# Layer 2 of a four-layer graph network: the newest tile's sum and maximum go ahead of the evacuation of the tile two steps back

## The chip, the cores and the metric

The kernel runs on the 8 cores of one Trainium2 chip, one graph on each core, with no traffic between them. A core has five engines with a queue of instructions each: PE (matrix products), DVE (vector work), ACT (activation functions), POOL (the general engine) and SP (here only for transfers). Each engine takes its own instructions in order, and they wait for each other by semaphores. The metric is the device time of one execution, in microseconds, set by the slowest core.

## What is computed

A graph has 1024 nodes with 128 features (x) and a 1024 x 1024 matrix of edge types (adj). Each of four layers is a residual step: normalise the rows, cut off at zero, apply a graph layer, add to x. The change touches layer 2, an attention layer whose scores are a sum of a row term and a column term:

```python
h = jnp.maximum(_layernorm(x, axis=-1), 0.0)
Wh = jnp.einsum('bnd,de->bne', h, W)
s_i = Wh @ a_src
s_j = Wh @ a_dst
e = jax.nn.leaky_relu(s_i[:, :, None] + s_j[:, None, :], negative_slope=0.2)
e = jnp.where(adj == 0, -jnp.inf, e)
attention = jax.nn.softmax(e, axis=-1)
x = x + jnp.einsum('bij,bjd->bid', attention, Wh)
```

Layers 0 and 3 are attention layers of other kinds, layer 1 is a mean over neighbours. A second pass over all edge types stands in the program behind a branch, for inputs that hold more than the types 0 and 1; the profiled execution does not take it.

## The kernel before

A core holds its whole graph on chip. The 1024 rows are 8 tiles of 128 rows (R = 8). All engines are programmed from one list of events, `order`, written out by hand: each engine walks through the list and issues what is its own part of an event. So the list sets the order on every engine, and an event that means nothing to an engine leaves its queue as it is.

In layer 2 the list comes from `tile_loop`, with the steps that `LOOPS["2"]` names. In step s each entry `(name, d)` is put down for tile s - d, and the letters A to D are places where other work is slipped in (`beside`). For a tile t, with g = 8 + t, the events mean:

- `front0`: on POOL, z = s_j + mask of tile t (L574; for tile 0 DVE does it); on ACT the ramp, 4 x relu(s_j + s_i), for a whole row of 1024 into two PSUM banks, `scores` (L1002). Two pairs of banks take turns.
- `front1`: on DVE only, the sum z + ramp with its row maximum in one instruction (L1306, whose second row in the profile is the read of the maximum), then the negated maximum as bias for the exponential (L1069).
- `exp`: on ACT, the exponential with its row sum, into `probs` (L1032). Two buffers.
- `turn`: on PE eight transposes of 128 x 128 into two PSUM banks, `turned` (L831), four into each; then the evacuation: DVE copies the first bank to `pT` (L1354), ACT the second (L1042). DVE also takes the reciprocal of the row sum (L1365).
- `out`: on PE eight products pT x Wh into the bank `out_ps` (L869), for the last tile into `spare`. Each product or transpose of 32-bit data is two passes in the counts of the profile for L869, and one for L831.
- `add`: on DVE, x = x + product x reciprocal (L1374).

There is one pair of banks for the turned tiles. The transposes into the first bank wait for DVE's copy of the tile before, those into the second for ACT's, by this line in the turn event of PE:

```python
if g >= 1:
    wait_pT(pe, g - 1, hf)
```

Ahead of the loop PE multiplies the identity with itself as filler (`warm`, L601), 8 and 4 times in steps 0 and 1 of layer 2; also at the very start of the program.

Of the kernel before, what the change touches and what calls it, by code (L numbers as in the profile page):

```python
# [15 lines left out]
B, N, D, P = 8, 1024, 128, 128  # L16
# [67 lines left out]
def order_of(all_types):  # L84
# [102 lines left out]

LOOPS = {
    "0": (("add", 4), ("turn", 2), ("exp", 1), "A", ("front0", 0), "B", ("front1", 0), "C", ("out", 3), "D"),
    "2": (("add", 4), ("front0", 0), "A", ("exp", 1), ("turn", 2), "B", ("front1", 0), "C", ("out", 3), "D"),  # L190
    "3": (("relu", 1), ("add", 5), ("front1", 2), ("turn", 3), ("exp", 2), "A", ("out", 4), ("front0", 0)),
    "3, all types": (("add", 4), ("front0", 0), ("front1", 0), ("turn", 2), ("exp", 1), ("out", 3)),
}
# [1263 lines left out]
```

## Time and profile before

| | us |
|---|---|
| timed executions, three | 152.16, 152.31, 150.61 (median 152.16) |
| profiled execution, its own time | 151.01 |
| its span on the slowest core, core 3 | 149.2 |
| spans of the eight cores | 147.2 to 149.2 |
| busy in the span, core 3: PE, DVE, ACT, POOL | 131.8, 118.7, 110.8, 66.3 |

The span runs from the first instruction of a core to its last; the profiled execution's own time holds 1.8 us beside it. The clock that PE was granted, as a mean over the span, is 0.994 to 1.000 of its full speed on the eight cores. Layer 2's loop of tiles lies between about 81 and 109 us of the span. PE's busy time counts overlapping instructions once; the ends of its instructions are modelled.

### The profile page before, as it was taken

What the parts mean: (1) busy time and instruction counts of PE and PEld (TensorE: products, weight loads), DVE (VectorE), ACT (ScalarE), POOL (GpSimd) and SP (SyncE); (2) the same over time, 40 slices, a digit from 0 to 9 for tenths busy, and PEclk for the clock granted to TensorE, in tenths of its full rate; (3) what the DMA queues carried; (4) which work ended last, traced back from release to release, by engine and by line L of the source; (5) the groups of instructions that cost most, each with busy time, mean ns of one, the idle gap of its engine ahead of it and who ended that gap; (6) DMA issues with size and microseconds to landing.
All of it is one profiled execution on the core that took longest, in us unless ns stands there. A gap on an engine that the chain in (4) does not pass through costs nothing.

```text
span 149.2 us, 3507 instructions; the slowest of 8 cores (147.2 to 149.2 us)
## 1 busy us (share of the span) xinstructions
PE 131.8 (88%) x1259; PEld 107.2 (72%) x1259; DVE 118.7 (80%) x359; ACT 110.8 (74%) x210; POOL 66.3 (44%) x79
## 2 busy tenths in 40 slices
PE   5879998999979989889978879999989789999780
PEld 5754674567657679589967769999984467777780
DVE  0868898998898997847998999999586589878850
ACT  3066779789893777888858999996856997887720
POOL 1695093996000005332751999901456275651000
PEclk9999999999999999999999999999999999999999
DMA  4789992000000000000000000000000000002021
GB/s 125 154 174 138 138 154 55 0 7 0 0 0 0 4 0 0 9 0 4 0 0 0 4 0 2 0 7 0 0 0 4 0 0 0 4 0 70 2 59 25
DMA packets 3748, 4.26 MB, mean 29 GB/s; under 512 B 272, under 2 KB 2448, under 8 KB 3728
## 3 DMA queue, kind: packets, MB, share of 16 engines
q0 software_dynamic: 1152, 2.10, 10.0%
q1 hardware_dynamic: 2576, 1.90, 4.9%
q8 instruction: 11, 0.18, 0.5%
q14 instruction: 9, 0.07, 0.2%
HBM read 5.57 MB, written 0.52 MB: 41 GB/s over the span
## 4 chain that ended last, share of the span: by engine, by line
PE 62%; DVE 14%; ACT 9%; issue 7%; DMA 4%; POOL 1%; SPq 1%; ACTq 0%; DVEq 0%
PE turned L831 11%; PE out_ps L869 8%; PE scores L460 4%; DMA w_early<-in_early 4%; PE scores L462 4%; PE scores L461 4%; PE out_ps L460 3%; PE out_ps L461 3%; PE out_ps L462 3%; ACT probs L1032 3%; DVE scores L1255 2%; PE scores L815 1%; PE scores L812 1%; PE scores L811 1%; DVE stats L1131 1%
## 5 line engine op out<-in xcount | busy, mean ns | idle before, releaser
L831 PE MATMUL turned<-ident,probs 128*128 128x128 f32 x192 | 25.4, 275 | 4.5 <-ACT probs L1032 3.4
L1032 ACT ACTIVATE probs<-z,exp_bias 128x1024 f32<-128x1024 f32 x24 | 27.6, 1152 | 0.0
L831 PEld LDWEIGHTS turned<-ident,probs 128*128 128x128 f32 x192 | 21.2, 141 | 7.4 <-ACT probs L1032 6.3
L509 POOL TENSOR_TENSOR rstd<-var_eps,minus_half 128x2 f32<-128x2 f32 (+1 forms) x11 | 9.4, 857 | 36.2 <-DVE minus_mean L1138 36.0
L1360 DVE TENSOR_TENSOR pT<-turned,pT 128x512 f16<-128x512 f32 x32 | 20.5, 683 | 3.7 <-ACT pT L1048 3.6
L1048 ACT ACTIVATE pT<-turned 128x512 f16<-128x512 f32 x32 | 17.4, 598 | 3.9 <-PE turned L831 3.9
L460 PE MATMUL out_ps<-val_hi,pT 128*128 128x128 f16 x112 | 19.5, 219 | 0.5 <-DVE xs L1374 0.5
L461 PE MATMUL out_ps<-val_lo,pT 128*128 128x128 f16 x112 | 19.5, 219 | 0.0
L462 PE MATMUL out_ps<-val_hi,pT 128*128 128x128 f16 x112 | 19.5, 219 | 0.0
L574 POOL TENSOR_TENSOR z<-s_j,minus 128x1024 f32<-128x1024 f32 x7 | 15.2, 2215 | 3.2 <-ACT s_j L974 3.2
L983 ACT ACTIVATE probs<-scores 128x512 f32<-128x512 f32 x16 | 9.6, 598 | 8.1 <-DVE scores L1255 8.0
L580 POOL TENSOR_TENSOR z<-z,minus 128x1024 f32<-128x1024 f32 x5 | 10.7, 2131 | 9.6 <-ACT z L1009 9.6
L601 PE MATMUL out_ps<-ident 128*128 128x128 f32 x94 | 13.1, 302 | 1.6 <-POOL ident L499 1.6
L869 PE MATMUL out_ps<-whv,pT 128*128 128x128 f32 x112 | 13.6, 274 | 0.0
L601 PEld LDWEIGHTS out_ps<-ident 128*128 128x128 f32 x94 | 12.5, 217 | 1.6 <-POOL ident L499 1.6
L1255 DVE COPY_PREDICATED scores<-code,scores 128x512 f32<-128x512 int16 x16 | 11.0, 688 | 2.6 <-PE scores L462 1.7
L869 PEld LDWEIGHTS out_ps<-whv,pT 128*128 128x128 f32 x112 | 13.1, 192 | 0.0
L925 ACT ACTIVATE hn<-xs,norm_bias,rstd 128x128 f32<-128x128 f32 x19 | 8.0, 485 | 6.0 <-POOL norm_bias L516 6.0
L460 PE MATMUL scores<-dst_hi,src_hi 128*128 128x512 f16 x28 | 10.6, 379 | 2.0 <-DVE src_lo L1187 1.3
L460 PEld LDWEIGHTS out_ps<-val_hi,pT 128*128 128x128 f16 x112 | 10.9, 98 | 1.4 <-issue 0.7
L461 PEld LDWEIGHTS out_ps<-val_lo,pT 128*128 128x128 f16 x112 | 11.0, 98 | 0.5
L1079 DVE CUSTOM_DVE_ANT_0 z<-scores,probs 128x512 f32<-128x512 f32 x16 | 11.0, 688 | 0.4
(264 smaller groups left out, 335.1 us busy)
## 6 DMA issues: line engine op xcount, KB each, us to landing
code<-in_adj POOLq DMA_DIRECT2D x8, 256.0 KB, 8.8
xs<-in_x SPq DMA_DIRECT2D x2, 256.0 KB, 3.8
w_later<-in_later SPq DMA_DIRECT2D x1, 384.0 KB, 7.7
w_early<-in_early SPq DMA_DIRECT2D x1, 256.0 KB, 6.2
out_x<-xs SPq DMA_DIRECT2D x1, 256.0 KB, 2.4
w_early<-in_early SPq DMA_DIRECT2D x1, 195.5 KB, 6.2
out_x<-xs SPq DMA_DIRECT2D x1, 128.0 KB, 3.4
out_x<-xs SPq DMA_DIRECT2D x2, 64.0 KB, 2.7
```

Source lines behind the costliest of these rows:

```text
L460: nc.tensor.matmul(psum, lhs[0], rhs[0], start=start, stop=False)
L461: nc.tensor.matmul(psum, lhs[0], rhs[1], start=False, stop=False)
L462: return nc.tensor.matmul(psum, lhs[1], rhs[0], start=False, stop=stop)
L574: nc.gpsimd.tensor_tensor(z[:, g % Z, :], s_j[:, :], minus[:, t, :], ALU.add).then_inc(z_ready, 1)
L601: nc.tensor.matmul(bank[:, 0:P], ident[:, :], ident[:, :], start=True, stop=True)
L831: mm = nc.tensor.transpose(turned[:, hf, j * P:(j + 1) * P], probs[:, g % 2, c * P:(c + 1) * P], ident[:, :])
L869: mm = nc.tensor.matmul(to, pT_whole(g)[:, c, :], whv[:, c, 0:D], start=c == 0, stop=c == R - 1)
L1032: nc.scalar.activation(probs[:, g % 2, :], z[:, g % Z, :], ACT.Exp, bias=exp_bias[:, g % 2:g % 2 + 1], accum_out=row_sum[:, g % 4:g % 4 + ...
L1048: nc.scalar.activation(pT_hi[:, g % 2, 4 * hf:4 * hf + 4, :], turned[:, hf, :].rearrange("p (j i) -> p j i", i=P), ACT.Copy).then_inc(pT_h ...
L1079: nc.vector.tensor_tensor_reduce(z[:, g % Z, ks], scores[:, 2 * hf, :], probs[:, g % 2, ks], 0.2, LOWEST, ALU.add, ALU.max, top[:, g % 2, ...
L1255: nc.vector.copy_predicated(base, mask, scores[:, 2 * hf + 1, :]).then_inc(picked, 1)
L1360: nc.vector.tensor_tensor(pT_lo[:, g % 2, 4 * hf:4 * hf + 4, :], turned[:, hf, :].rearrange("p (j i) -> p j i", i=P), pT_hi[:, g % 2, 4 * ...
```

## The change

One entry of one tuple moves: in layer 2's steps `("turn", 2)` stands behind `("front1", 0)` and the place C, ahead of `("out", 3)`, where it stood behind `("exp", 1)`.

```diff
 LOOPS = {
     "0": (("add", 4), ("turn", 2), ("exp", 1), "A", ("front0", 0), "B", ("front1", 0), "C", ("out", 3), "D"),
-    "2": (("add", 4), ("front0", 0), "A", ("exp", 1), ("turn", 2), "B", ("front1", 0), "C", ("out", 3), "D"),
+    "2": (("add", 4), ("front0", 0), "A", ("exp", 1), "B", ("front1", 0), "C", ("turn", 2), ("out", 3), "D"),
```

On PE, ACT, POOL and SP the order of instructions stays word for word the same, since `front1` of layer 2 has a part on DVE alone. On DVE it changes in steps 2 to 7.

On DVE, from the sum of tile 1 on (steps 1 and 2), before: `row_max` is the maximum's read, `exp_bias` the bias, `pT` the evacuated tile, `row_inv` the reciprocal.

```order
L1306 ISA z,row_max<-z,scores 128x1024
L1306 ISA row_max 128x1
L1069 TENSOR_SCALAR exp_bias<-row_max 128x1
L1354 COPY pT<-turned 128x512
L1365 RECIPROCAL row_inv<-row_sum 128x1
L1306 ISA z,row_max<-z,scores 128x1024
L1306 ISA row_max 128x1
L1069 TENSOR_SCALAR exp_bias<-row_max 128x1
```

The same place on DVE now:

```order
L1306 ISA z,row_max<-z,scores 128x1024
L1306 ISA row_max 128x1
L1069 TENSOR_SCALAR exp_bias<-row_max 128x1
L1306 ISA z,row_max<-z,scores 128x1024
L1306 ISA row_max 128x1
L1069 TENSOR_SCALAR exp_bias<-row_max 128x1
L1354 COPY pT<-turned 128x512
L1365 RECIPROCAL row_inv<-row_sum 128x1
```

The copy of tile 0 and its reciprocal stand behind the sum and the bias of tile 2, which they were ahead of.

On DVE, a step with all its parts, from the addition of tile 0 on (step 4), before: `xs` is x.

```order
L1374 SCALAR_TENSOR_TENSOR xs<-out_ps,row_inv,xs 128x128
L1354 COPY pT<-turned 128x512
L1365 RECIPROCAL row_inv<-row_sum 128x1
L1306 ISA z,row_max<-z,scores 128x1024
L1306 ISA row_max 128x1
L1069 TENSOR_SCALAR exp_bias<-row_max 128x1
```

The same step on DVE now:

```order
L1374 SCALAR_TENSOR_TENSOR xs<-out_ps,row_inv,xs 128x128
L1306 ISA z,row_max<-z,scores 128x1024
L1306 ISA row_max 128x1
L1069 TENSOR_SCALAR exp_bias<-row_max 128x1
L1354 COPY pT<-turned 128x512
L1365 RECIPROCAL row_inv<-row_sum 128x1
```

Here the copy of tile 2 and its reciprocal moved behind the sum and the bias of tile 4; the addition stays first.

## Rows read from the trace of the kernel before

**Rows 1.** Chain that ended last, core 3: start us, us, engine, tile, line.
```profile
88.88 1.79 PE out_ps L869 x16
...
104.84 1.79 PE out_ps L869 x16
106.63 1.80 PE spare L869 x16
108.45 0.36 DVE xs L1374
```

**Rows 2.** Two windows, core 3: busy us of PE, PEld, DVE, ACT, POOL, clock, DMA.
```profile
90.67:106.63 15.96, 15.96 (x146) 15.95 (x145) 14.33 (x47) 14.16 (x25) 7.82 (x6) 1.00 0.01 2
84.84:88.80 3.96, 2.15 (x17) 1.85 (x18) 3.80 (x10) 3.96 (x7) 3.96 (x3) 1.00 0.00 0
```

**Rows 3.** Timeline of PE, core 3: start us, us, idle before and its releaser in brackets.
```profile
81.94 2.90 PE L601 MATMUL out_ps<-ident 128*128 128x128 f32 x24
85.58 1.09 PE L831 MATMUL turned<-ident,probs 128*128 128x128 f32 x8 [0.74 <-ACT probs L1032]
87.75 1.14 PE L831 MATMUL turned<-ident,probs 128*128 128x128 f32 x8 [1.08 <-ACT probs L1032]
```

**Rows 4.** Timeline of ACT, core 3: start us, us.
```profile
85.43 1.10 ACT L1002 ACTIVATE scores<-s_j,whv 128x1024 f32<-128x1024 f32 x1
87.51 0.19 ACT L1032 ACTIVATION_READ_ACCUMULATOR probs<-z,exp_bias 128x1 f32 x1
...
96.03 1.11 ACT L1002 ACTIVATE scores<-s_j,whv 128x1024 f32<-128x1024 f32 x1
98.20 0.58 ACT L1042 ACTIVATE pT<-turned 128x512 f32<-128x512 f32 x1
98.68 1.11 ACT L1002 ACTIVATE scores<-s_j,whv 128x1024 f32<-128x1024 f32 x1
```

**Rows 5.** Timeline of DVE, core 3, steps 1 and 2.
```profile
84.92 1.21 DVE L1306 CUSTOM_DVE_ANT_0 z<-z,scores 128x1024 f32<-128x1024 f32 x1
...
86.17 0.15 DVE L1069 TENSOR_SCALAR exp_bias<-row_max 128x1 f32<-128x1 f32 x1
86.27 0.69 DVE L1354 COPY pT<-turned 128x512 f32<-128x512 f32 x1
...
86.95 1.20 DVE L1306 CUSTOM_DVE_ANT_0 z<-z,scores 128x1024 f32<-128x1024 f32 x1
```

**Rows 6.** Timeline of POOL, core 3: the rows of tiles 2 and 3.
```profile
84.16 4.23 POOL L574 TENSOR_TENSOR z<-s_j,minus 128x1024 f32<-128x1024 f32 x2
```

**Rows 7.** Timeline of DVE, core 3, step 6.
```profile
96.03 0.35 DVE L1374 SCALAR_TENSOR_TENSOR xs<-out_ps,row_inv,xs 128x128 f32<-128x128 f32 x1
96.46 0.69 DVE L1354 COPY pT<-turned 128x512 f32<-128x512 f32 x1
...
97.31 1.22 DVE L1306 CUSTOM_DVE_ANT_0 z<-z,scores 128x1024 f32<-128x1024 f32 x1
...
98.57 0.15 DVE L1069 TENSOR_SCALAR exp_bias<-row_max 128x1 f32<-128x1 f32 x1
```

**Rows 8.** Timeline of PE on core 7: its last matmuls.
```profile
144.34 0.61 PE L861 MATMUL spare<-val_hi,pT 128*128 128x128 f16 x8
```

**Rows 9.** Two windows at the end of core 7, columns as in rows 2.
```profile
143.16:147.12 3.96, 1.79 (x33) 1.62 (x29) 1.29 (x5) 0.00 (x0) 0.00 (x0) 1.00 0.18 50
147.10:147.20 0.10, 0.00 (x0) 0.00 (x0) 0.00 (x0) 0.00 (x0) 0.00 (x0) 0.60 0.00 0
```

**Rows 10.** PE's groups, core 3, at 3 to 4.5 and 82 to 84.8: busy, mean ns.
```profile
L601 PE MATMUL out_ps<-ident 128*128 128x128 f32 x9 | 2.1, 421 | 0.0
L601 PE MATMUL out_ps<-ident 128*128 128x128 f32 x24 | 2.9, 277 | 0.0
```

**Rows 11.** Timeline of PE at the opening, core 1, then core 6.
```profile
1.56 5.00 PE L601 MATMUL out_ps<-ident 128*128 128x128 f32 x30 [1.56 <-POOL ident L499]
1.56 6.55 PE L601 MATMUL out_ps<-ident 128*128 128x128 f32 x30 [1.56 <-POOL ident L499]
```

## Prediction

> **What bounds the kernel now.** I read the chain of waits first, then each engine's instructions in order of time through layer 2. Times are on core 3, the slowest, from the start of its span. A tile's round on PE is its eight transposes ("turn") and the eight products of the tile before it ("out"). In the chain [rows 1] turn(1) is followed by out(0) at 88.88, and so on to out(7), whose end at 108.45 releases the last addition. Between rounds there is nothing: from 90.67 to 106.63 PE is busy 15.96 us of 15.96 [rows 2], six rounds of 2.66 us. Nor do these rounds hide waits: the 16 passes of out(6), 1.79 us from 104.84 to 106.63, take as long as those of out(7), 1.82 us, which have no transposes ahead of them. So once turn(1) has started, layer 2 is a fixed stretch of PE work, and a change can act in three ways only: it moves the start of turn(1), it opens gaps between rounds, or it changes PE's clock.
>
> Ahead of the loop PE runs 24 filler passes until 84.84, turn(0) from 85.58 to 86.67, and then stands idle for 1.08 us [rows 3]. Turn(1) starts when the exponential of tile 1 is there: ACT reads its sum until 87.70, PE goes at 87.75, so a hand-over costs 0.05 us [rows 3, 4].
>
> **The change, part by part.** No instruction is added or removed, and PE, ACT, POOL and SP keep their order. Only DVE's moves: from step 2 to step 7 the copy of the first half of the turned tile, with its reciprocal, goes behind the sum with maximum (L1306) and the bias (L1069) of the newest tile. DVE takes its instructions in order, so each copy now also waits for what that sum waits for: ACT's ramp (L1002) and POOL's masked row (L574). Who waits for the copy: the next turn, which overwrites the bank that it reads, and behind that turn in PE's queue everything else.
>
> *Step 2, the first copy.* Before, copy(0) ran from 86.27, as soon as the bias of tile 1 was out, to 86.96 [rows 5], 0.8 us ahead of turn(1). Now the sum of tile 2 is first. Its inputs: the ramp ends at 85.43 + 1.10 = 86.53 [rows 4]; POOL's row at about 86.3, half of two rows of 4.23 us from 84.16 [rows 6]. A sum starts 0.17 us after the ramp (96.03 + 1.11 = 97.14, sum at 97.31) [rows 4, 7], so here at 86.70. From a sum's start to its bias is 1.25 us (84.92 to 86.17), from the bias to the copy 0.10, the copy 0.69 [rows 5]: 86.70 + 1.25 + 0.10 + 0.69 = 88.74, and with the hand-over turn(1) starts at 88.79. That is 1.04 us later, say 1.05. The bounds: a sum that starts as soon as the bias is out, at about 86.3, gives 0.65; one that starts no earlier than it did, at 86.95, gives 1.3. I take 1.05, from the wait that the loop itself shows.
>
> *Steps 3 to 7, the other copies.* If each copy were late by as much, six rounds would be lost, so I went through the loop. What makes it cheap is that ACT is not behind PE: it has no idle time here, its period (one ramp at 96.03, the next at 98.68) is 2.65 us, and its copy of a second half starts at 98.20 [rows 4], although the turn that it needs ended near 96.86 (88.88 and three rounds). It keeps its place while PE moves 1.05 us back, which leaves it 0.3 us. From step 4 on the ramp is then done before DVE wants it, and the sum starts straight behind the addition. DVE's own cycle against PE: addition 0.04 after out ends, 0.43 to the next instruction, 1.26 from sum to bias, 0.10, copy 0.69 [rows 5, 7], hand-over 0.05: 2.57 us from one turn to the next, under PE's 2.66. So the other copies cost nothing, with a cover of 0.09 us. If a hand-over is 0.17 instead of 0.05, it is 2.69, and four rounds lose 0.03 each: 0.1 us. The same for ACT's loop: half a turn, copy, ramp, sum, copy come to 4.8 us over two rounds of 5.32.
>
> Only the exponential of the last tile can come to wait for its bias, a fraction of a microsecond, and PE needs it more than a round later. Steps 8 to 10 have no sum, and their order is as before. The work behind out(7) hangs on its addition at 108.45 [rows 1] and moves as a whole.
>
> *PE's clock.* The gap before turn(1) grows from 1.08 to 2.12 us, and with the 0.74 before turn(0) PE is idle 2.86 of the 3.96 us from 84.84 to 88.80, where before it was busy 2.15 of them, at a granted clock of 1.00 [rows 2]. Does the clock survive that? No row of this loop shows it; the end of the program does. On core 7 the last matmul ends at 144.95 [rows 8], and the granted clock of the slice from 147.10 on is 0.60 [rows 9]: between full and half, so it fell 2.17 us after that matmul, though PE had been busy 1.79 us of the last 3.96 [rows 9]. The new stretch is sparser. On other cores the fall came later after the end, so it is not the same on each; but there are eight cores, and the slowest counts.
>
> The Trainium skill (TensorE: Matmul & The Clock Gate, What's actually happening) says that idleness gates this clock to half and sustained work releases it, with only these two levels. The end of this trace agrees with it. By that rule a fall here would halve PE's pace right behind turn(1); without a fall the sum stays at its first term.
>
> The price of a spell at the lower level: in the opening, filler passes take 421 ns each where those before the loop take 277 [rows 10], and 30 of them last 5.00 us on core 1 and 6.55 on core 6 [rows 11], against 2.90 x 30/24 = 3.6 us at the pace of the loop [rows 3]: 1.4 to 2.9 us lost until the pace is full. In the loop a part of the spell lies in the gap itself, so I go by the low end and take 1.6. PE has no slack, so all of it shows.
>
> **The sum.** 1.05 + 0 + 1.6 = 2.65 us on the span. The profiled execution took 151.01 us around its span of 149.2, the three timed ones 152.16, 152.31 and 150.61; the mean of the four is 151.5, and I put the sum on that: 154.2 us (153.7 by the profiled execution alone).
>
> **The rivals.**
> *The clock stays* on the cores that set the time. For it: the slices of the loop show 1.00 everywhere before, the longest single gap stays at 2.12 us, just under the 2.17 of core 7, and a fall on a core that is early (spans run from 147.2 to 149.2) costs little. Against it: core 7's fall after a busier stretch. Then only the first copy counts: 151.5 + 1.05 = 152.6 us.
> *DVE becomes the bound, or the spell is long.* One mechanism: PE at half pace for as long as the opening's slowest core, 2.9 us, with the first copy: 151.5 + 1.05 + 2.9 = 155.5 us, 2.6% slower. It decides if the lower level holds into the third round. A DVE cycle over 2.66 us would add to it only 0.1 to 0.4 us.
> *Not slower.* PE would have to make up for the late start: if its rounds were really paced by ACT (period 2.65, no idle) and were shorter by themselves, 1.05 us over seven rounds asks for 2.51 us a round. Against it is out(7), as slow as out(6) without anything to wait for. A second way: the sum of tile 2 finds its inputs early and the exponentials run ahead; but ACT has no idle time to run into. 151.5 us.
>
> **How the numbers follow.** First copy and one short spell, 154.2 us: 0.52. Clock stays, 152.6: 0.28. Long spell, 155.5: 0.14. Not slower, 151.5: 0.04; the rest is unforeseen. The runs before scatter by 1.1%, so each case has some 0.8 us to either side; 152.2 to 155.7 us leaves out half of the lowest cases and the top of the long spell, 2 in 10. A measurement of this kernel tells about 2% from no change, which is 3.0 us: the first case crosses it one time in four, the long spell four times in five: slower 0.25, faster 0.02, the same 0.73.
>
> **What would show it.** In the changed kernel: copy(0) behind the sum of tile 2, ending near 88.7; turn(1) released by DVE's copy, not by the exponential, 3.2 us after turn(0) started instead of 2.17; ACT without idle time before its copies; rounds of 2.66 us from the place where the clock is full, and up to twice that before; a granted clock of 0.5 on several cores in the slice behind turn(1), which lowers their means from 1.000 to some 0.98. It is wrong if the gap ahead of turn(1) stays near 1.1 us, if every round grows, or if all cores keep 1.000 and the span grows by 1 us only, which is the first rival.

## The result, and the profile after

The changed kernel takes 154.25 us in the median (153.51 to 154.48), the kernel before 152.16; the ratio is 1.0158, with a 95% interval of 1.0108 to 1.0209. So it is slower, by 1.1 to 2.1%; whether by 2% is not settled. The profiled execution took 154.25 us itself, around a span of 152.4. A few executions below ran with one die slower than the other (two of them took 168 us); they stay out of the ratios and of the counts of executions.

The first view is the list of cores of the changed kernel: span, and the mean clock that PE was granted.

```profile
core 0: 150.4 us, clock 1.000
core 1: 152.4 us, clock 0.978
core 2: 149.9 us, clock 0.988
core 3: 150.3 us, clock 0.995
core 4: 152.4 us, clock 0.985
core 5: 151.6 us, clock 0.987
core 6: 150.6 us, clock 0.989
core 7: 151.3 us, clock 0.984
```

Before, all stood at 0.994 to 1.000. Six cores are now under 0.99, and the rows from here on are of core 1, which lost most, and of core 3, which kept its clock in the loop. First core 1: the chain that ended last, in order of time, which answers to [rows 1], with start us, us, what.

```profile
86.69 0.11 DVE z L1306
86.79 1.04 issue
...
88.03 0.70 DVE pT L1354
88.73 0.14 issue
88.87 1.94 PE turned L831 x8
90.81 3.41 PE out_ps L869 x16
94.22 1.22 PE turned L831 x8
95.44 1.79 PE out_ps L869 x16
97.23 0.88 PE turned L831 x8
98.10 1.78 PE out_ps L869 x16
...
103.43 1.79 PE out_ps L869 x16
105.22 0.07 issue
105.29 1.06 PE turned L831 x8
```

The chain now comes to PE through DVE: sum of tile 2, copy(0), turn(1). Then turn(1) takes 1.94 us and out(0) 3.41; from turn(3), at 97.23, on a turn adds 0.88 us to the chain and an out 1.78 or 1.79. The last two rows are a second, small gap, ahead of turn(6).

PE's timeline on the same core, which answers to [rows 3], shows what PE waited for.

```profile
85.56 1.09 PE L831 MATMUL turned<-ident,probs 128*128 128x128 f32 x8 [0.74 <-ACT probs L1032]
88.87 1.94 PE L831 MATMUL turned<-ident,probs 128*128 128x128 f32 x8 [2.21 <-DVE pT L1354]
```

PE's idle time ahead of turn(1) is 2.21 us instead of 1.08, and its releaser is DVE's copy instead of the exponential. DVE on core 1, which answers to [rows 5]:

```profile
86.17 0.15 DVE L1069 TENSOR_SCALAR exp_bias<-row_max 128x1 f32<-128x1 f32 x1
86.69 1.22 DVE L1306 CUSTOM_DVE_ANT_0 z<-z,scores 128x1024 f32<-128x1024 f32 x1 [0.36 <-ACT scores L1002]
...
87.95 0.15 DVE L1069 TENSOR_SCALAR exp_bias<-row_max 128x1 f32<-128x1 f32 x1
88.03 0.69 DVE L1354 COPY pT<-turned 128x512 f32<-128x512 f32 x1
```

The sum of tile 2 stands ahead of the copy and waits 0.36 us for ACT's ramp. The copy starts at 88.03, not at 86.27 as on core 3 before; the two can be compared, since turn(0) starts at 85.56 here and at 85.58 there.

Two windows of core 1 and then one of core 0, columns as in [rows 2]; the number behind the five busy times is the granted clock.

```profile
88.00:94.00 6.00, 5.13 (x24) 5.17 (x25) 2.86 (x8) 5.09 (x8) 6.00 (x4) 0.50 0.00 0
95.00:99.00 4.00, 4.00 (x39) 4.00 (x37) 3.28 (x10) 3.46 (x6) 1.73 (x1) 1.00 0.01 2
```

```profile
88.00:94.00 6.00, 5.07 (x46) 5.11 (x47) 5.06 (x13) 6.00 (x10) 6.00 (x4) 1.00 0.00 1
```

In the same six microseconds PE was busy as long on both cores, but it worked on 24 passes on core 1 at 0.50, which is 1.2 GHz, and 46 on core 0 at 1.00. That pair is the cleanest reading of the case: equal busy time, half the work. On cores 2, 4, 5, 6 and 7 the clock stood at 0.50 for 3.4 us, on core 1 for 6.8 us. It fell between 0.9 us ahead of turn(1) (core 1) and 0.6 us behind its start (cores 4 and 5).

The second gap, on DVE of core 3, steps 6 and 7, answers to [rows 7]:

```profile
97.42 0.35 DVE L1374 SCALAR_TENSOR_TENSOR xs<-out_ps,row_inv,xs 128x128 f32<-128x128 f32 x1 [0.31 <-PE out_ps L869]
97.69 1.21 DVE L1306 CUSTOM_DVE_ANT_0 z<-z,scores 128x1024 f32<-128x1024 f32 x1
...
100.08 0.35 DVE L1374 SCALAR_TENSOR_TENSOR xs<-out_ps,row_inv,xs 128x128 f32<-128x128 f32 x1 [0.30 <-PE out_ps L869]
100.66 1.22 DVE L1306 CUSTOM_DVE_ANT_0 z<-z,scores 128x1024 f32<-128x1024 f32 x1 [0.23 <-issue]
```

In step 6 the sum follows the addition after 0.27 us; in step 7 after 0.58, and the profile names nothing that it waited for. It is so on all eight cores (0.17 to 0.23 us of "issue" ahead of the sum of tile 7).

ACT's ramp of step 6 on the same core, which answers to [rows 4]:

```profile
96.35 1.11 ACT L1002 ACTIVATE scores<-s_j,whv 128x1024 f32<-128x1024 f32 x1
```

It starts 10.45 us after turn(0), which starts at 85.90 on this core now; before, 96.03 was 10.45 us after turn(0) too. So ACT kept its place while PE moved back, and the sum at 97.69 does not wait for it.

From the starts of turn(0), turn(1) and of the last addition, the loop breaks up as follows (us). With the stretch from turn(0) to turn(1) as the first round, the sixth runs from turn(5) to turn(6).

| | turn(0) to turn(1) | sixth round | turn(1) to last addition |
|---|---|---|---|
| before, all cores | 2.17 to 2.18 | 2.66 to 2.67 | 20.70 to 20.71 |
| after, cores 0 and 3 | 3.30 to 3.31 | 2.96 | 20.97 |
| after, cores 2, 4 to 7 | 3.30 to 3.31 | 2.89 to 2.90 | 22.37 to 22.55 |
| after, core 1 | 3.31 | 2.90 | 23.76 |

So each core pays 1.13 us ahead of turn(1). Behind it cores 0 and 3 pay 0.26 more: 0.30 in the sixth round and 0.03 in the one behind it, less 0.08 in the round behind turn(1), which is 2.68 instead of 2.76. Those whose clock fell pay 1.4 to 1.6 on top, core 1 2.8.

### The profile page after: what moved, and what is told of

Its sections match the earlier page's. It is cut to its first block, busy times and chain, and to the rows that moved or that the text cites. A ratio compares the mean times of both kernels' runs of the same rounds, so it can differ in the third digit from the quotient of the medians.

```text
span 152.4 us, 3507 instructions; the slowest of 8 cores (149.9 to 152.4 us)
## 1 busy us (share of the span) xinstructions
PE 135.2 (89%) x1259; PEld 110.5 (72%) x1259; DVE 118.4 (78%) x359; ACT 111.0 (73%) x210; POOL 66.3 (43%) x79
## 4 chain that ended last, share of the span: by engine, by line
PE 62%; DVE 16%; ACT 9%; issue 7%; DMA 2%; POOL 2%; DVEq 0%; ACTq 0%; POOLq 0%
PE turned L831 11%; PE out_ps L869 9%; PE scores L460 4%; PE scores L462 4%; PE scores L461 4%; PE out_ps L460 3%; PE out_ps L462 3%; PE out_ps L461 3%; ACT probs L1032 2%; DVE stats L1131 2%; DMA xs<-in_x 2%; DVE scores L1255 2%; PE scores L815 1%; PE scores L811 1%; PE scores L812 1%
## 5 line engine op out<-in xcount | busy, mean ns | idle before, releaser
L831 PE MATMUL turned<-ident,probs 128*128 128x128 f32 x192 | 26.7, 284 | 5.8 <-ACT probs L1032 2.3
L831 PEld LDWEIGHTS turned<-ident,probs 128*128 128x128 f32 x192 | 22.3, 146 | 8.7 <-ACT probs L1032 5.0
L869 PE MATMUL out_ps<-whv,pT 128*128 128x128 f32 x112 | 15.3, 295 | 0.0
L869 PEld LDWEIGHTS out_ps<-whv,pT 128*128 128x128 f32 x112 | 14.7, 212 | 0.0
```

Of the source, the lines that this page charges most:

```text
L831: mm = nc.tensor.transpose(turned[:, hf, j * P:(j + 1) * P], probs[:, g % 2, c * P:(c + 1) * P], ident[:, :])
L869: mm = nc.tensor.matmul(to, pT_whole(g)[:, c, :], whv[:, c, 0:D], start=c == 0, stop=c == R - 1)
```

## The experiments

The theory: (a) the first copy that goes behind a sum holds up PE once, since ACT keeps its place while PE moves back; (b) the longer gap lets PE's clock fall on most cores; (c) a third, small loss sits at the sum of tile 7, of unknown cause. Rivals: every late copy costs a round; the clock falls for a reason that has nothing to do with the gap; the pause in step 7 belongs to that tile's data.

**The first copy early again.** The changed order, except in step 2.

```diff
-    order += tile_loop(LOOPS["2"], 2, R, beside)
+    loop, first = tile_loop(LOOPS["2"], 2, R, beside), ("turn", 2, 0, R)
+    loop.remove(first)
+    loop.insert(loop.index(("front1", 2, 2, R + 2)), first)
+    order += loop
```

> The changed order in steps 3 to 7, the old order in step 2: copy(0) again ahead of the sum of tile 2. Theory (a late copy is paid once, in the step where the order first changes, because ACT keeps its place while PE moves back): turn(1) 2.17 us after turn(0) as before; copy(1) now behind the sum of tile 3, done near 91.4, so the round behind turn(1) grows from 2.76 to about 3.65; the other rounds 2.66, the sixth up to 0.3 more; granted clock 1.00 in the loop on all cores, since PE is busy 2.9 us between the two gaps. 0.9 to 1.2 us over before, ratio 1.006 to 1.008. Rival 1 (all the loss hangs on the first copy alone): ratio 1.000 to 1.002, round 2.76. Rival 2 (every late copy costs its own round): all six rounds above 3 us, 2 us or more over before.

Measured: 152.9 us, ratio 1.0072 (1.0039 to 1.0105). PE's timeline on core 3:

```profile
87.46 1.14 PE L831 MATMUL turned<-ident,probs 128*128 128x128 f32 x8 [1.08 <-ACT probs L1032]
88.44 1.95 PE L869 MATMUL out_ps<-whv,pT 128*128 128x128 f32 x16
91.24 1.06 PE L831 MATMUL turned<-ident,probs 128*128 128x128 f32 x8 [0.86 <-DVE pT L1354]
```

Turn(1) is back at the exponential, and the wait for DVE's copy has moved to turn(2). The round behind turn(1) is 3.78 us, 0.13 over what was expected, the next ones 2.66 to 2.69, the sixth 2.90 to 2.97. So the loss is neither tied to tile 0 (rival 1) nor paid per tile (rival 2): it is paid where the new order begins. One thing missed: on core 4 the clock fell, though PE was at work between its two gaps, and in 10 of 11 executions one or two cores have a mean under 0.993. The third experiment shows that the order of before has such cores too. For the same reason the ratio says little here, though it lies where it was expected: the loop of the cores that kept their clock is 1.39 us longer than before.

**Only the first copy late.** The order of before, with copy(0) alone behind the sum and bias of tile 2; `LOOPS` is the old one.

```diff
-    order += tile_loop(LOOPS["2"], 2, R, beside)
+    loop, first = tile_loop(LOOPS["2"], 2, R, beside), ("turn", 2, 0, R)
+    loop.remove(first)
+    loop.insert(loop.index(("front1", 2, 2, R + 2)) + 1, first)
+    order += loop
```

> The old order, with only copy(0) and its reciprocal moved behind the sum and bias of tile 2. Theory (the first late copy makes the gap, and the gap lets PE's clock fall): turn(1) 3.3 us after turn(0); clock at 0.50 behind it on most of the cores, for about as long as in the changed kernel (3.4 us); rounds 2.66 from there, the sixth without the 0.25 us that it grew by in the changed kernel; 1.9 us or a little more over before, ratio 1.012 to 1.016. Rival (the fall of the clock comes from the changed rounds behind it): clock 1.00 and ratio 1.007.

Measured: 154.41 us, ratio 1.0164 (1.0109 to 1.0218): all of the change's loss, by one moved copy. Turn(1) comes 3.30 us after turn(0), the sixth round is 2.66 to 2.67 on every core, and the clock fell on seven of eight cores, for 3.4 us on six and 6.8 on one. PE on core 0:

```profile
88.56 1.51 PE L831 MATMUL turned<-ident,probs 128*128 128x128 f32 x8 [2.21 <-DVE pT L1354]
89.87 3.18 PE L869 MATMUL out_ps<-whv,pT 128*128 128x128 f32 x16
92.89 1.04 PE L831 MATMUL turned<-ident,probs 128*128 128x128 f32 x8
```

The rival falls: the rounds behind are of the old order, and the clock falls all the same.

**Filler in the gap.** The changed kernel with PE kept at work between turn(0) and turn(1).

```diff
-(1, "C"): [("warm", 4, (2,) + g2, OUT)],
+(1, "C"): [("warm", 4, (2,) + g2, OUT)], (2, "D"): [("warm", 8, (2,) + g2, OUT)],
```

> The changed kernel with eight more filler products of PE (16 passes, about 1.75 us) between turn(0) and turn(1), into the bank where filler went before. They compute nothing that is used. Theory (the fall of the clock is due to PE's idle stretch): turn(1) still released by DVE's copy, 3.3 us after turn(0); clock 1.00 through the loop on all eight cores; the sixth round still 0.25 us long; 1.4 us over before, ratio 1.008 to 1.010, against 1.016 of the changed kernel. Rival (the clock falls for another reason, with the load or the program's length): cores at 0.50 behind turn(1), ratio 1.016.

Measured: 152.3 us, ratio 1.0033 (1.0003 to 1.0062). PE on core 3:

```profile
85.44 1.09 PE L831 MATMUL turned<-ident,probs 128*128 128x128 f32 x8 [0.74 <-ACT probs L1032]
86.37 1.95 PE L601 MATMUL out_ps<-ident 128*128 128x128 f32 x16
88.75 1.06 PE L831 MATMUL turned<-ident,probs 128*128 128x128 f32 x8 [0.42 <-DVE pT L1354]
```

Turn(1) is as late as in the changed kernel, 3.31 us after turn(0), and every core shows 1.00 in the loop; in none of 12 executions did a core's mean fall under 0.993. So PE's idle gap is the cause of the fall, and by the medians 1.95 us of the changed kernel's time hang on it. But the ratio missed: 1.0033, not 1.008, although the loop of each core is 1.39 us longer than before. That sent me to the kernel before: of its 28 executions in that comparison, 23 had one to four cores under a mean clock of 0.993, with a median of 152.2 us; the five without any have 150.9. The profiled execution of before, at 151.01 us with all cores from 0.994, is like the five; the median is not.

**Less filler, old order.** The kernel before without the four filler products of step 1.

```diff
-(0, "D"): [("warm", 8, (2,) + g2, OUT)], (1, "C"): [("warm", 4, (2,) + g2, OUT)],
+(0, "D"): [("warm", 8, (2,) + g2, OUT)],
```

> The kernel before, DVE's order untouched, without the four filler products (eight passes, 0.87 us) of step 1: PE idle for about 1.6 us ahead of turn(0) and 1.08 us behind it, 2.7 us of 3.8. Theory (a sparse stretch of PE is enough for the fall): turn(1) still 2.17 us after turn(0), released by the exponential; clock at 0.50 near turn(1) on some or most cores; those lose 1.2 to 1.7 us there; ratio 1.005 to 1.011. Rival (only a single idle time as long as 2.2 us does it): clock 1.00, ratio 1.000.

Measured: 152.31 us, ratio 1.0037 (1.0001 to 1.0072), under what was expected, for the reason just given. In its profiled execution five cores show the fall, with turn(1) 2.17 us after turn(0) as before: the round behind turn(1) is 4.12 to 4.40 us instead of 2.76. PE on core 0:

```profile
86.00 1.09 PE L831 MATMUL turned<-ident,probs 128*128 128x128 f32 x8 [1.63 <-ACT probs L1032]
88.17 1.97 PE L831 MATMUL turned<-ident,probs 128*128 128x128 f32 x8 [1.08 <-ACT probs L1032]
```

Nothing waits for DVE here, and turn(1) takes 1.97 us. No single gap is over 1.63 us, so the rival with one long idle time falls. Its other twelve executions have two to six cores under a mean of 0.993 each, so the profiled one is no exception.

**The pause in step 7.** The version with the filler, and one clearing of a small tile more at the start of DVE's program, where it waits for data.

```diff
-                        settled(nc.vector.memset(seen[:, :], 0.0))
+                        [settled(nc.vector.memset(seen[:, :], 0.0)) for _ in range(2)]
```

> The changed kernel with the filler in the gap, and one more clearing of a small DVE tile at the start of the program, where DVE waits for its data. It computes nothing new and moves every later DVE instruction back by one place. In the changed kernel the sum of tile 7 starts 0.25 us late on every core with nothing to wait for. Theory (the pause belongs to a place in DVE's stream of instructions): it now falls on the instruction before that sum, the addition of tile 3, which has 0.3 us of idle time ahead of it: the sixth round is 2.66 to 2.75 us instead of 2.96; the others unchanged. Rival (the pause belongs to tile 7, for instance to an input that the profile does not show): sixth round 2.96, sum of tile 7 late as before. Time: 0.2 us under the version with the filler alone, 152.1.

Measured: 151.97 us, ratio 1.0007 (0.9969 to 1.0044). DVE on core 3, step 7:

```profile
99.82 0.35 DVE L1374 SCALAR_TENSOR_TENSOR xs<-out_ps,row_inv,xs 128x128 f32<-128x128 f32 x1 [0.30 <-PE out_ps L869]
100.09 1.21 DVE L1306 CUSTOM_DVE_ANT_0 z<-z,scores 128x1024 f32<-128x1024 f32 x1
```

The sum follows after 0.27 us, as in the other steps, and the sixth round is 2.66 to 2.67 us on all cores. The same instruction on the same data is no longer late when it stands one place further on, so the pause does not belong to tile 7 or to its input. The other runs fit: with the first copy early and with the filler alone as many DVE instructions stand ahead of this sum as in the changed kernel, and all their cores show the pause (0.17 to 0.24 us); in the orders of before more stand ahead, and none shows it. That it belongs to a place in DVE's program is thus likely, but it was not seen at its new place.

**Four more places.** The same with more clearings.

```diff
-                        settled(nc.vector.memset(seen[:, :], 0.0))
+                        [settled(nc.vector.memset(seen[:, :], 0.0)) for _ in range(5)]
```

> As the run before, with four more clearings instead of one. Theory (a place in the stream): the pause falls four instructions ahead of the sum of tile 7, on the bias of tile 6 or its neighbour, so that copy(4) comes 0.2 us late and the fifth round grows by 0.1 to 0.3 us, the sixth being 2.66 to 2.75. Rival (it belongs to tile 7): fifth round 2.66, sixth 2.96.

Measured, in one execution: 153.49 us, with one core whose clock fell at 9 us, in the opening, far ahead of the loop; so the time says nothing of the edit. All rounds behind turn(1) are 2.66 to 2.69 us, the fifth too, so this expectation missed in part: the pause left tile 7, but it can't be seen where I put it. What pauses is open.

**The kernel before with filler.** If the old order, too, loses its clock there, filler must help it.

```diff
-(1, "C"): [("warm", 4, (2,) + g2, OUT)],
+(1, "C"): [("warm", 4, (2,) + g2, OUT)], (2, "D"): [("warm", 4, (2,) + g2, OUT)],
```

> The kernel before, order untouched, with four filler products of PE (eight passes, 0.87 us) between turn(0) and turn(1). Theory (the kernel before, too, loses its clock there on some core in most executions: 23 of its 28 undisturbed ones had one to four cores under a mean clock of 0.993, at a median near 152.2 us, the five without 150.9): no core under 0.993, turn(1) still 2.17 us after turn(0), rounds 2.76 and 2.66: 150.8 to 151.1 us, ratio 0.990 to 0.994, ahead of both kernels. Rival 1 (those low clocks come from elsewhere, the end of the program for instance): ratio 1.000. Rival 2 (the filler delays turn(1)): turn(1) more than 2.2 us after turn(0), ratio 1.000 to 1.004.

Measured: 151.09 us, ratio 0.9951 (0.9918 to 0.9983), the fastest of all kernels here. PE on core 3:

```profile
86.22 1.09 PE L831 MATMUL turned<-ident,probs 128*128 128x128 f32 x8 [0.75 <-ACT probs L1032]
87.15 1.06 PE L601 MATMUL out_ps<-ident 128*128 128x128 f32 x8
88.40 1.14 PE L831 MATMUL turned<-ident,probs 128*128 128x128 f32 x8 [0.19 <-ACT probs L1032]
```

Turn(1) keeps its place, 2.18 us after turn(0), still released by the exponential. In 12 of 13 executions no core is under 0.993; in the thirteenth, the profiled one, the fall on core 2 lies at 11.2 to 14.7 us, far from the loop. The kernel before, run beside it, again had cores under 0.993 in 16 of 21 executions. No trace shows where these falls lie; that filler at this one place takes them away puts them here.

## Why the prediction was right, and where a step missed

The direction, the path and the likeliest case came out as forecast: a first copy behind the sum of tile 2, one late turn(1), and a clock that falls there. That the time agrees to 0.05 us (154.2 for 154.25) is luck, since every part of the sum was off and the errors cancelled. The experiments give a ladder: before with the clock held 151.09; the late copy 151.97; with the pause 152.30; with the fall of the clock 154.25. These are medians of different series of runs, in which the kernel before took 152.12 to 152.16. By the intervals of the ratios the step of the pause is not clear of the noise (1.0007 and 1.0033); its 0.30 us in the sixth round is. Against the sum, the base was 0.4 us too high and the first copy, in time, 0.2; the other copies' 0 was 0.3 too low and the clock's 1.6 was 0.35 too low.

- *Step 2, the first copy.* The mechanism is as put: on core 1 the sum starts at 86.69 (forecast 86.70), the copy ends at 88.72 (88.74). Turn(1) starts 0.15 us behind it, where I had taken 0.05 from ACT's hand-over; the term is 1.13 us instead of 1.05. Part of it comes back in the round behind turn(1), 2.68 instead of 2.76, so that the loop grows by 1.08 when nothing else happens (the version shifted by one place, 3.31 and 20.65 against 2.17 and 20.71). In time that is 0.9 us, 151.97 against 151.09.
- *Steps 3 to 7, "the other copies cost nothing".* It holds for the copies: rounds of 2.66 to 2.69, and the first experiment shows that the loss is paid once. ACT did keep its place, as its ramp of step 6 shows. DVE's cycle is shorter than I wrote, even with a hand-over of 0.15, since the sum follows the addition after 0.27 us and not 0.43. But the sixth round grew by 0.24 to 0.30, which this step did not have: 0.3 us in the ladder. The cause is the pause of DVE ahead of the sum of tile 7, which no trace of the old order shows; where the pause comes from stays open. It costs PE more than the 0.07 us that the chain of core 1 shows as a gap: the turn behind it adds 1.06 us to the chain instead of 0.88, since it no longer starts under the end of the products ahead.
- *PE's clock.* That it falls, on most cores and behind turn(1), is shown by the windows and by the filler; for the price I took 1.6 us from the opening, and single spells cost 1.40 to 1.58. The slowest core is another matter: core 1 was low for 6.8 us, up to 94.8 and so into the round of turn(2), and lost 2.8. That is the rival with the long spell (2.9), on one core; with core 4 it set the time. By the ladder the term is 1.95 us, between the two cases. The Trainium skill (TensorE: Matmul & The Clock Gate, What's actually happening) has two levels only for this clock, and the windows of the profiled executions agree: 1.00 and 0.50, with one between them only where a slice holds both.
- *The sum's base, "the mean of the four is 151.5".* This was wrong, as was the use of 1.00 in the profiled execution as a sign that the old order keeps its clock. Most timed executions of before already held a fall on some core, worth 0.8 to 1.0 us (ratio 0.9951; 152.12 against 151.09), so the fall was partly in the base and I counted it again in full. The base without it is 151.1, 0.4 us less than I took.
- *The rivals.* "The clock stays" is the time of the version with filler: 152.3 measured, 152.6 forecast, again with a base too high and no pause in the sum. "Not slower" fell with the rounds of 2.66 us, which are as long as before. The likeliest outcome, the same within 2%, holds the measured 1.6%, but the interval reaches over 2%.

## What to carry to other kernels

Where an engine's loop is full, a step that comes late once shifts the whole loop once: look for the first step of the new order and for the engine that keeps its place, not at every step. A sparse stretch of PE just ahead of a dense one can cost more than its own length, and some filler into a bank that is free takes the loss away; read the clocks of all cores in all executions for that, since one profiled execution may be the lucky one. A price should be put on a base that is known to be free of it.

## What the runs showed of the hardware that was not expected

- The clock fell with PE's longest idle time at 1.63 us and another of 1.08 close by, and, as the effect of filler on the kernel before suggests, on some cores with 0.74 and 1.08 only; it fell on some cores and not on others in one execution of one program. How that is decided, these runs don't show.
- DVE paused for 0.17 to 0.23 us ahead of one instruction on all cores, with nothing named by the profile; one instruction more at the start of the program, and the pause was gone there. Its cause is open.
- From the end of the first DVE copy to the transposes that wait for it PE took 0.15 us, three times what it took behind ACT's exponential.
